# A two-block attention and expert kernel: head scores of one chunk taken feature-major by TensorE, half of the forget expansion by ScalarE, and a new order of calls

## The edit

Three edits, and a new order of calls on four engines.

1. **Scores of chunk 1, feature-major.** `k_kx(1)` is now one matmul that leaves features on the partitions. VectorE's `k_kx0(1)` only demodulates, and ScalarE adds the bias in place (`k_kxT`). For offsets 1 to 8 TensorE multiplies by an identity rolled by 8 rows per offset (`k_rolled`, 4 groups of 2 matmuls 128x256, into the banks of the units), VectorE multiplies two offsets at once by the keys (`k_rolled_products`, 128x512 from PSUM, 4 times), ScalarE squares for offset 0 (`k_square`), and TensorE sums the 8 features of each head (`k_dots`, 18 matmuls with 16 columns). `k_scores(1, n)` reads those sums out of PSUM. `k_rows` turns the keys back to token rows for `k_weighted`. `k_kx(1)`, `k_products(1, n)` and `k_sums(1, n)` are gone from VectorE. Chunk 0 keeps the old way.
2. **Half of the own forgets on ScalarE.** `m_own_forgets(c, 1)` leaves VectorE; ScalarE does it in 16 activations 128x32 with a per-partition scale.
3. **Tables.** `w_ident` grows from 128 to 272 columns and `vecs` from 7 to 8.

```diff
-            by_tile(M_BANK[c][1], xk[c], kwT[:]).then_inc(k_pe[c]("kx"), 1)
+            if c:
+                nc.tensor.matmul(M_BANK[c][1], kwT[:], xk[c], start=True, stop=True).then_inc(k_pe[c]("kx"), 1)
+            else:
+                by_tile(M_BANK[c][1], xk[c], kwT[:]).then_inc(k_pe[c]("kx"), 1)
+        def k_rolled(g):
+            pe.wait_ge(*k_act[1].done("kxT"))
...
+            elif g == 4:
+                pe.wait_ge(*k_dve[1].done("prod1"))
+            for i, o in enumerate((2 * g - 1, 2 * g)):
+                last = nc.tensor.matmul(ROLLED[g][:, i * CH:(i + 1) * CH], rolled[:, o * D1:o * D1 + P], kx0[1], start=True, stop=True)
+            last.then_inc(roll_pe(f"roll{g}"), 1)
+        def k_rows():
+            pe.wait_ge(*k_act[1].done("kxT"))
+            turned(M_BANK[1][1], kx0[1]).then_inc(k_pe[1]("rows"), 1)
+        def k_dots(g):
...
+            pe.wait_ge(*(k_dve[1].done(f"prod{g}") if g else roll_act.done("square")))
+            for n in tiles:
+                for o in (2 * g - 1, 2 * g) if g else (0,):
+                    at = o * CH + n * P
+                    last = nc.tensor.matmul(DOTS[n][:, o * H1:(o + 1) * H1], prod[:, at:at + P], of_head, start=True, stop=True)
+            last.then_inc(dots_pe(f"dots{g}"), 1)
...
+        def k_kxT():
+            act.wait_ge(*k_dve[1].done("kx0"))
+            copy(kx0[1], kx0[1], ACT.Identity, bias=vecs[:, 7:8]).then_inc(k_act[1]("kxT"), 1)
+        def k_square():
...
+            act.wait_ge(*k_dve[0].done("sd1"))
+            copy(prod[:, 0:CH], kx0[1], ACT.Square).then_inc(roll_act("square"), 1)
+        def m_own_forgets(c):
+            act.wait_ge(*g_dve[c].done("fb"))
...
+            for h in range(H1):
+                last = copy(fm[:, 1, h, :], own_later[:], scale=fb[c][:, 0, H1 + h:H1 + h + 1])
+            last.then_inc(g_act[c]("fm1"), 1)
...
+        def k_rolled_products(g):
+            dve.wait_ge(*roll_pe.done(f"roll{g}"))
...
+            tt(prod[:, (2 * g - 1) * CH:(2 * g + 1) * CH].rearrange("p (o t) -> p o t", o=2), ROLLED[g].rearrange("p (o t) -> p o t", o=2),
+               kx0[1].unsqueeze(1).broadcast_to([P, 2, CH]), ALU.mult).then_inc(k_dve[1](f"prod{g}"), 1)
```

4. **The order.** In block 0's attention keys now go ahead of queries, the loads of the last two tiles are interleaved anew, and the modulated input of the experts is made earlier. Of the list this shows as, for example:

```diff
         a_scores(3)
+        f_y(0)
         a_pv(2)
-        f_y(0)
         f_r0(0)
```

More of the change, by code:

```diff
@@ L1314, in tensor @@
         unit_down(35)
-        m_forgets(0, 0)
+        m_forget_logits(0)
+        m_project_k(0)
+        k_x2T(1)
+        m_project_v(0)
+        k_kx(1)
+        m_forgets(0, 0)
+        k_rolled(1)
+        k_rolled(2)
+        k_rolled(3)
+        k_rolled(4)
+        k_dots(0)
+        k_dots(1)
+        k_dots(2)
+        k_dots(3)
+        k_dots(4)
         m_forgets(0, 1)
-        k_x2T(1)
-        k_kx(1)
+        k_rows()
         m_states(0, 0, 0)
@@ L1322, in tensor @@
         m_states(0, 1, 1)
-        m_keys(0)
-        m_gate_rank(0)
-        m_gate(0)
         k_mix(1, 0, 0)
@@ L1329, in tensor @@
         k_mix(1, 1, 1)
+        m_keys(0)
         k_y(1)
+        m_gate_rank(0)
+        m_gate(0)
         m_forget_logits(1)
@@ L1343, in tensor @@
         m_states(1, 1, 1)
+        m_queries(0)
+        m_keys(1)
+        m_key_query(0)
+        m_outputs(0, 0)
+        m_outputs(0, 1)
         s_early(0)
+        m_gate_rank(1)
         s_ogT(0)
-        m_keys(1)
-        m_gate_rank(1)
         s_x3T(0)
@@ L1718, in scalar @@
         k_exp(0, 0)
+        k_exp(0, 1)
         unit_silu(28)
+        expert_scale(12)
+        expert_scale(13)
         unit_silu(29)
-        expert_scale(12)
         unit_silu(30)
-        k_exp(0, 1)
-        expert_scale(13)
-        expert_scale(14)
         unit_silu(31)
         unit_silu(32)
+        unit_silu(33)
+        expert_scale(14)
+        expert_scale(15)
+        unit_silu(34)
+        unit_silu(35)
+        expert_scale(16)
         k_y2T(0)
-        unit_silu(33)
+        expert_scale(17)
         m_tanh(0)
         m_squares(0)
-        expert_scale(15)
         m_planes(0)
-        unit_silu(34)
-        unit_silu(35)
+        k_x2T(1)
+        k_kxT()
         m_value(0)
-        expert_scale(16)
-        expert_scale(17)
+        m_own_forgets(0)
+        k_square()
         m_key_rows(0)
-        k_x2T(1)
-        k_kxdup(1)
+        k_scores(1, 0)
+        k_scores(1, 1)
+        k_exp(1, 0)
+        k_rows()
         m_keep(0, 0, 0)
+        k_exp(1, 1)
         m_keep(0, 0, 1)
         m_keep(0, 1, 0)
-        k_scores(1, 0)
         m_keep(0, 1, 1)
@@ L1764, in scalar @@
         m_keep(1, 1, 0)
+        m_query_rows(0)
         m_keep(1, 1, 1)
+        m_queries(0)
+        s_square(0)
+        m_keys(1)
         s_ogT(0)
-        m_keys(1)
+        s_x3T(0)
         m_gate_rank(1)
-        s_x3T(0)
         s_t(0)
@@ L1774, in scalar @@
         s_e1(0)
+        m_gate(1)
         unit_silu(36)
@@ L2116, in k_weighted @@
                 dve.wait_ge(*k_dve[c].done(f"pn{n}"))
+            if c and n == 0 and which == 0:
+                dve.wait_ge(*rows_act.done("rows"))
             if c and n == 0 and which == 0:
@@ L2752, in vector @@
         s_weights(1, "compared")
+        s_weights(1, "ranks")
+        s_weights(1, "kept")
+        s_weights(1, "sum")
         unit_mul(52)
+        s_weights(1, "over")
+        s_weights(1, "weights")
         unit_mul(53)
         unit_mul(54)
-        s_weights(1, "ranks")
         unit_mul(55)
-        s_weights(1, "kept")
-        s_weights(1, "sum")
-        s_weights(1, "over")
-        s_weights(1, "weights")
         unit_mul(56)
```

625 lines of the change are left out of this document (319 added, 306 removed).

## What the kernel has to compute

```python
# _L1_cond_ref: per batch b, weights modulated by the condition s
kx = modulated_linear(x, s, k_aff_w, k_aff_b, k_w, k_b).reshape(B, N, 16, 8)
scores = einsum('bnhd,bnjd->bnhj', kx, kx) / sqrt(8)     # 16x16 per token
out = einsum('bnhj,bnjd->bnhd', softmax(scores), kx).reshape(B, N, 128)
out = modulated_linear(out, s, o_aff_w, o_aff_b, o_w, o_b)
# _L1_attn_ref: per step, head; A = h_kk + diag(lamb), 8x8
log_f = log_sigmoid(x @ Wf + delta); beta = sigmoid(x @ Wbet)
h_kk = exp(log_f) * h_kk + (beta*k) k^T ; h_kv = exp(log_f) * h_kv + (beta*k) v^T
o_t = solve(A, q_t) . h_kv ; og = o * gate ; og = og * rsqrt(mean(og*og) + eps)
```

## Where the time went without the edit

| | us |
|---|---|
| median of 3 runs (lowest, highest) | 314.08 (311.88, 315.5) |
| the profiled execution, its own time | 314.52 |
| its span, first to last instruction of core 6, the slowest | 312.9 |
| spans of cores 0 to 3 | 302.4, 300.5, 303.2, 300.4 |
| spans of cores 4 to 7 | 312.5, 312.3, 312.9, 310.5 |
| TensorE busy | 259.2 (83%) |
| VectorE busy | 195.4 (62%) |
| ScalarE busy | 119.9 (38%) |
| GpSimd busy | 47.9 (15%) |

### Profiler output for the unedited kernel

How to read it: one execution, slowest core, us unless ns; L and a number is a source line. 1 busy time by engine, 2 the same in 40 slices (tenths; PEclk the granted TensorE clock), 3 DMA queues, 4 the chain that set the end, 5 groups by cost and what they waited for, 6 DMA issues and landing times.

```text
span 312.9 us, 7543 instructions; the slowest of 8 cores (300.4 to 312.9 us)
## 1 busy us (share of the span) xinstructions
PE 259.2 (83%) x2635; PEld 204.5 (65%) x2635; DVE 195.4 (62%) x475; ACT 119.9 (38%) x281; POOL 47.9 (15%) x64
## 2 busy tenths in 40 slices
PE   3699687998799999999998810777879499999994
PEld 2435445486689897888986700764565387779894
DVE  0238889796463254398647998977646887433431
ACT  2012453326232447369245421005132135535853
POOL 7124351131010211121302000000000100000122
PEclk9999999788668888888888855587566579999999
DMA  6999950000000000400000000000000000000000
GB/s 159 299 351 298 251 185 3 1 2 3 2 0 0 2 0 3 64 0 2 0 2 4 4 0 0 1 2 2 3 4 2 0 1 3 2 0 3 0 18 19
DMA packets 7777, 13.28 MB, mean 42 GB/s; under 512 B 4039, under 2 KB 6637, under 8 KB 6973
## 3 DMA queue, kind: packets, MB, share of 16 engines
q1 hardware_dynamic: 7741, 12.81, 14.0%
HBM read 12.29 MB, written 0.51 MB: 41 GB/s over the span
## 4 chain that ended last, share of the span: by engine, by line
PE 64%; DVE 15%; issue 11%; ACT 5%; POOL 2%; DMA 1%; DVEq 1%; POOLq 0%; ACTq 0%
PE ps L875 9%; PE ps L876 9%; PE ps L896 9%; PE ps L1000 6%; PE ps L263 5%; PE ps L1080 3%; PE ps L329 2%; PE ps L320 2%; PE ps L297 2%; ACT shared L1442 2%; DVE shared L511 1%; PE ps L1023 1%; PE ps L916 1%; DVE shared L436 1%; DVE shared L2264 1%
## 5 line engine op out<-in xcount | busy, mean ns | idle before, releaser
L1931 DVE TENSOR_TENSOR p_hid<-p_sil,ps 128x256 f32<-128x256 f32 x68 | 27.8, 418 | 31.9 <-ACT p_sil L1442 24.4
L1442 ACT ACTIVATE p_sil<-ps 128x256 f32<-128x256 f32 x68 | 25.3, 385 | 32.2 <-PE ps L876 28.1
L1000 PE MATMUL ps<-w_ident,shared 128*128 128x128 f32 x128 | 19.5, 328 | 16.7 <-DVE shared L2120 16.7
L1000 PEld LDWEIGHTS ps<-w_ident,shared 128*128 128x128 f32 x128 | 19.2, 243 | 16.9 <-issue 16.9
L1442 ACT ACTIVATE p_scaled<-ps,p_cw 128x128 f32<-128x128 f32 x68 | 21.2, 365 | 18.0 <-PE ps L896 15.0
L263 PE MATMUL ps<-shared 128*128 128x512 f32 x48 | 26.5, 690 | 1.5 <-ACT shared L359 0.8
L875 PE MATMUL ps<-p_yT,w_w 128*128 128x256 f32 x72 | 25.7, 444 | 0.0
L876 PE MATMUL ps<-p_yT,w_w 128*128 128x256 f32 x72 | 25.5, 442 | 0.0
L896 PEld LDWEIGHTS ps<-w_w,p_hid 128*128 128x128 f32 x144 | 22.5, 223 | 2.6 <-issue 1.2
L896 PE MATMUL ps<-w_w,p_hid 128*128 128x128 f32 x144 | 23.5, 310 | 0.2 <-DVE p_hid L1931 0.2
L875 PE MATMUL ps<-p_xnT,w_w_up 128*128 128x256 f32 x64 | 20.6, 406 | 0.0
(11 more groups left out here) (247 smaller groups left out, 488.8 us busy)
## 6 DMA issues: line engine op xcount, KB each, us to landing
w_w<-w SPq DMA_DIRECT2D x1, 2304.0 KB
w_w_up<-w_up SPq DMA_DIRECT2D x1, 2048.0 KB
shared<-w_qkv SPq DMA_DIRECT2D x1, 1536.0 KB, 8.6
late<-early_rows SPq DMA_DIRECT2D x1, 1183.0 KB, 11.0
w_w<-w SPq DMA_DIRECT2D x1, 1152.0 KB
w_w_dn<-w_dn SPq DMA_DIRECT2D x1, 1024.0 KB
shared<-w_out SPq DMA_DIRECT2D x1, 512.0 KB, 10.3
shared<-x SPq DMA_DIRECT2D x1, 256.0 KB, 12.0
```

The source lines that it names most:

```text
L1000: last = nc.tensor.matmul(tile_(M_BANK[c][0], n), weighted[:, at:at + D], ident[:], start=(o == 0), stop=(o == H1 - 1))
L1442: return nc.scalar.activation(out_, in_, func, **kw)
L1931: tt(hid[:, u % RING, :], sil[:, u % RING, :], UP_BANK[u % RING][:, CH:2 * CH], ALU.mult).then_inc(mul, 1)
```

## A guess before measuring

TensorE bounds the experts, VectorE the middle, and mutual waits the chain to unit 36. Unit 36 moves +2.9 (norm), -5.8 (chain) and -5.0 (attention), giving a span of 305.0 and a forecast of 306.0 us, range 298.5 to 314.0.

## Measured

Run time went down by 4.5%.

| | before | after |
|---|---|---|
| median, us (lowest to highest, runs) | 314.46 (311.88 to 315.5, 4) | 300.67 (299.52 to 315.25, 4) |
| ratio, 95% interval | | 0.955 (0.951 to 0.960) |
| the profiled execution, us | 314.52 | 299.52 |
| span of the slowest core | 312.9 (core 6) | 298.0 (core 4) |
| span and granted clock of core 0 | 302.4, 0.898 | 297.0, 0.905 |

In the profiled execution of the kernel before one die had a lower TensorE clock in block 0's experts, and its four runs, 311.88 us and more, all lie above the 303.4 to 305.1 us that it takes where no core has that clock (in ctrl_before and the runs beside it); in the changed kernel one run of five had it (315.25). So the ratio holds both the change of the work and a change of that clock; in a second comparison, where both kernels had runs without it, the ratio is 0.989 (0.985 to 0.994).

The account below looks back on a forecast made before the run.

Parts of the forecast that it names:

- Rival 3: Middle: less TensorE idle time raises the clock, chunk 1's mix takes 8.0 us, all attention waits go; 302 us, chance 0.25.
- End of the attention, -5.0: End of block 0's attention: reordered calls remove VectorE's waits, so unit 0 starts at 81.0, 5.0 us earlier.
- rival 2: End of block 0's attention: its waits only turn into other waits and nothing is won there; 311 us, chance 0.22.
- TensorE full, so all is kept: Block 0's experts: TensorE is full at a clock of 0.80, so whatever is won ahead is kept through them.
- `k_x2T(1)` 3.4 earlier: After block 0's experts: with projections behind the downs, chunk 1's transpose comes at 167.0 instead of 170.39, before the attention's gain.
- Gates 4.9 later: Chunk 0's gates, behind about ten more matmul groups, come at 165.9 instead of 161.00, before the attention's gain.
- The norm +2.9: End of chunk 0's norm: 2.9 us later, between 1.1 and 4.7, from VectorE's work and idle time, before the attention's gain.
- The first elimination step, +5.3 on the path: Middle: chunk 1's first elimination step, moved ahead of chunk 0's norm, adds 5.3 us to VectorE's work there.
- I count nothing: Middle: ScalarE's 16 own-forget activations per chunk take 3.2 us, but add nothing to the forecast time.
- rival 1: Middle: chunk 1's new scores run as a serial chain across engines, making the kernel slower; 318 us, chance 0.08.
- Dots 4.9, rolled 4.3: TensorE in the middle: 18 dots take 4.9 us and eight rolled matmuls 4.3, within 16.68 us of idle time.
- From the norm to unit 36, -5.8: Chunk 0's norm to unit 36: 12.2 us instead of 18.0, of which 4.3 from the transpose's earlier start; bounds 4.3 and 6.8.

Follow-up runs that it names:

- ctrl_before: The kernel before, run again unchanged: 304.37 us in the profiled execution, its twelve runs going up to 317.32.
- attention_only: The kernel before with the changed order of calls up to unit 10 alone: 298.60 us, ratio 0.983.
- elimination_behind_norm: The changed kernel with the first step of chunk 1's elimination put back behind chunk 0's norm: 303.20 us.
- square_first: The changed kernel with ScalarE's square of chunk 1's keys moved ahead of the 16 own-forget activations: 297.79 us.
- ctrl_after: The changed kernel, run again unchanged: 300.17 us in the profiled execution, its six runs going up to 316.55.
- projections_between: The changed kernel with chunk 0's first two projections back among block 0's last downs, and a tanh misplaced on ScalarE: 303.79 us.
- own_forgets_vector: The changed kernel with the second half of the own forgets back on VectorE in both chunks: 297.85 us.
- filled_gap: The changed kernel with TensorE's two key transposes moved ahead of the dots and done three times over: 297.81 us.

## Afterwards

### Why the prediction came out as it did

The forecast was 306.0 us, -8; measured were 300.67, -14, inside the range. That the range held is luck in part, as two errors stood against each other in the sum. On cores with the full clock the change gives 3.2 us (the second ratio) to 5.4 (core 0), less than forecast, and the clock of block 0's experts gives 9.9 us where it returns, which was not forecast at all. Rival 3 had 302, close to the measured time, but from other terms.

- *End of the attention, -5.0.* Measured -5.1 on core 0 and -5.6 in attention_only. The step held, and with it rival 2 is out. Of the three waits, all went, and one of 1.29 us came, for the transposes of the experts' input.
- *TensorE full, so all is kept.* It held for time, but the prediction took core 6's clock of 0.80 for a constant of the stage, though it had read that the cores of the other die end 10 us earlier. That is the largest miss: the changed kernel ran block 0's experts at 1.00.
- *`k_x2T(1)` 3.4 earlier.* Measured 4.0 beyond the attention's 5.1. *Gates 4.9 later*: 4.0 later than the attention's gain would have them.
- *VectorE's work, 58.9.* Measured 57.7. *The norm +2.9* (1.1 to 4.7): measured +4.8. The step that failed is that VectorE's work sets the norm, with an idle time carried over from before. Two terms failed in it, against each other. The first elimination step, +5.3 on the path, lies in a wait for TensorE and costs 0.5 (elimination_behind_norm). And "I count nothing" for ScalarE's 16 activations failed: their price was well sized (3.2 forecast, 3.50 measured), and it did stand in ScalarE's idle time, but I looked for who waits for the activations and not for who stands behind them. It was the square, for it the dots, for them chunk 1's maximum: square_first took 2.4 us off by moving one call. That is rival 1's chain in part, with 2.75 us of wait in place of 7. In the means the norm of ctrl_after stands 5.3 us behind that of attention_only; square_first gives back 2.5 of these. The gates stand 2.9 later there, and how the rest splits was not tried cleanly (projections_between).
- *Dots 4.9, rolled 4.3.* Measured 5.55 and 3.69; over the cores of ctrl_after the dots take 4.3 to 6.6. The prediction calls the group of the earlier trace rows cold, but the granted clock there was 1.00 (53.5 to 54.5), so its 0.135 us a pass is not a price at the low clock.
- *From the norm to unit 36, -5.8.* Measured -5.1 (18.9 to 13.8). The 4.3 of the late transpose went as said.
- *Rival 3, the clock comes back.* In the middle it did for chunk 1's mix, which takes 7.9 us at a granted clock of 1.00 in place of 10.3 at 0.70 on core 0, without the idle time ahead of it. The rival put the mix before at 0.53, the clock of a stretch that is mostly idle; on core 6 it ran at 0.67. TensorE on core 0, before and then now:

```profile
186.80 10.33 PE L1000 MATMUL ps<-w_ident,shared 128*128 128x128 f32 x64 [16.86 <-DVE shared L2120]
```

```profile
172.23 5.89 PE L1039 MATMUL ps<-w_ident,shared 128*128 128x128 f32 x48
```

  (16 more follow at 179.11, 2.02 us.) The clock over the whole middle is 0.75 in both, with the dots now at the low one on most cores. Where it came back with a price was block 0's experts, whose 0.81 the rival named and did not change.

On the two places where the prediction weighed the Trainium skill. The estimate of 3.4 us for 16 activations, from the figures of the Trainium skill, "ScalarE: Activation LUTs", section "What ACT_TABLE_LOAD costs", is near the measured 3.50, against 0.68 on VectorE. The rule of the Trainium skill, "ScalarE: Activation LUTs", section "Rules for kernel authors", to multiply on VectorE agrees with own_forgets_vector (297.85 against 300.17), though here the loss came by way of the queue. And the Trainium skill, "TensorE: Matmul & The Clock Gate", Part 1, has the throttled state as the default, left by activity: filled_gap agrees in the mean, where more matmuls ahead made the dots shorter (4.57 us in place of 5.56), and so does the mix.

### What to carry to other kernels

When work moves to an engine that is idle, look at what now stands behind it in that engine's queue, and at who waits for that; the price of the moved work itself may be nothing. An addition to an idle stretch is read from the waits around it, not from the sum of busy times: 5.3 us of VectorE's work cost 0.5 us in front of the norm and 3 us behind it. A wait of one engine, and the clock behind it, are compared over all cores and not on the one that shows them best. And before a gain is forecast from a profile, look whether all cores had the same clock in the stage that it is multiplied with.
